# A second engine fetches one tile in 64 of a gather by single rows

**Profiler page.** One profiled execution on the slowest core, in us unless ns is written; L12 is line 12 of the kernel. 1 busy time (PEld: TensorE's weight loads), 2 busy tenths in 40 slices (PEclk: granted clock), 3 DMA queues, 4 the chain that ended last, 5 costly groups with the idle time before them and its releaser, 6 DMA issues.

```text
span 10898.1 us, 169011 instructions
## 1 busy us (share of the span) xinstructions
PE 6063.0 (56%) x33212; PEld 5077.9 (47%) x33212; DVE 4546.7 (42%) x11039; ACT 2102.0 (19%) x5704; POOL 7772.3 (71%) x8227
## 2 busy tenths in 40 slices
PE   3555555535555555877777775344444455555556
PEld 2444444434444544666666664333333333333334
DVE  4444444413333333888888885122222222222222
ACT  1000000000000001666666663000000001111111
POOL 4777777677777775766666665777777767777775
PEclk8666666656666665888888886555655556656655
DMA  4111111122222221211111111111111111111111
GB/s 53 30 32 30 31 31 31 29 53 59 60 59 60 59 60 42 43 41 41 41 41 41 41 41 29 29 29 29 29 30 29 29 30 34 35 34 34 34 35 38
DMA packets 600927, 424.95 MB, mean 39 GB/s; under 512 B 425325, under 2 KB 468401, under 8 KB 600193
## 3 DMA queue, kind: packets, MB, share of 16 engines
q0 software_dynamic: 262912, 350.68, 15.2%
q1 hardware_dynamic: 324273, 64.68, 3.1%
q10 hardware_dynamic: 13008, 3.28, 0.2%
HBM read 386.43 MB, written 31.54 MB: 38 GB/s over the span
## 4 chain that ended last, share of the span: by engine, by line
POOL 51%; issue 24%; DVE 10%; PE 9%; ACT 3%; DVEq 1%; DMA 1%; POOLq 0%; SPq 0%; ACTq 0%
POOL ringS L861 26%; POOL srcI L861 12%; POOL dstI L861 12%; PE psA L1211 7%; ACT onehot L1148 2%; PE psD L1211 1%; DVE prod L1575 1%; PE psB L1211 1%; DVEq L2165 1%; DVE psB L1575 1%; DVE onehot L1575 1%; DVE work L1575 1%; DVE vecs L1575 1%; DVE vecA L1575 1%; DVE psB L1753 1%
## 5 line engine op out<-in xcount | busy, mean ns | idle before, releaser
L861 POOL DMA_INDIRECT ringS<-tab_h,ixS x3328 | 3143.1, 944 | 1254.6 <-issue 1033.1
L1575 DVE TENSOR_TENSOR acc<-acc,psA 64x128 f32 (+2 forms) x1040 | 293.8, 282 | 4136.2 <-PE psA L1211 4020.5
L1211 PE MATMUL psA<-onehot,msg 128*64 128x128 f32 x6656 | 1425.2, 404 | 1056.0 <-DVE onehot L1575 733.9
L1211 PE MATMUL psA<-onehot,ringS 128*65 128x128 f32 (+2 forms) x4992 | 1114.0, 415 | 1586.8 <-DVE onehot L1575 858.3
L861 POOL DMA_INDIRECT srcI<-tab_h,ixS x1664 | 1571.7, 945 | 507.4 <-issue 506.8
L1211 PEld LDWEIGHTS psA<-onehot,msg 128*64 128x64 f32 x6656 | 1285.3, 216 | 1312.6 <-issue 1310.7
L861 POOL DMA_INDIRECT dstI<-tab_h,ixS x1560 | 1473.4, 944 | 475.7 <-issue 475.4
L1211 PEld LDWEIGHTS psA<-onehot,ringS 128*65 128x65 f32 (+2 forms) x4992 | 1023.0, 257 | 1655.1 <-issue 1655.0
L1575 DVE TENSOR_TENSOR onehot<-psD,rel 128x1024 f32<-128x1024 f32 x832 | 1015.2, 1220 | 249.9 <-issue 249.9
L861 POOL DMA_INDIRECT ringS<-tab_sheaf,ixS x832 | 791.7, 952 | 459.0 <-issue 238.8
L1211 PE MATMUL psA<-onehot,srcI 128*65 128x128 f32 (+2 forms) x2496 | 559.2, 417 | 766.1 <-DVE onehot L1575 538.7
(11 more groups left out here) (253 smaller groups left out, 8252.3 us busy)
## 6 DMA issues: line engine op xcount, KB each, us to landing
side<-tab_h SPq DMA_DIRECT2D x9984, 0.2 KB
ringS<-tab_h,ixS POOLq DMA_INDIRECT x3328
side<-tab_h SPq DMA_DIRECT2D x3328, 0.5 KB
srcI<-tab_h,ixS POOLq DMA_INDIRECT x1664
dstI<-tab_h,ixS POOLq DMA_INDIRECT x1560
ringS<-tab_sheaf,ixS POOLq DMA_INDIRECT x832
attr<-in_edge_attr SPq DMA_DIRECT2D x207, 64.0 KB
srcI<-tab_sheaf,ixS POOLq DMA_INDIRECT x416
```

The source lines that it names most:

```text
L861: pool.indirect_dma_start(slot, None, table[:, :], bass.IndirectOffsetOnAxis(ap=index, axis=0))\
L1211: return nc.tensor.matmul(out_, lhsT, rhs, start=start, stop=stop)
L1575: return v.tensor_tensor(out_, a, b, op)
```

**Old kernel.**

- time, median of 3 runs: 10899.2 us (10898.38 to 10900.62)
- profiled execution: time, span: 10899.94 us, 10898.1 us
- GpSimd busy: 7772.3 us (71%)
- TensorE busy: 6063.0 us (56%)
- VectorE busy: 4546.7 us (42%)
- ScalarE busy: 2102.0 us (19%)
- chain that ended last: POOL 51%, issue 24%, DVE 10%, PE 9%, ACT 3%

**Computes.**

```python
h = relu(layernorm(x)); x = x + sage(h)        # two SAGE convolutions, h[src] summed by dst, 64 and 128 wide
h = relu(layernorm(x)); x = x + sheaf(h)       # messages from both ends of an edge, summed
h = relu(layernorm(x)); x = x + linear(h)      # x = [h[tgt], h[src]-h[tgt]], summed by tgt
h = relu(layernorm(x)); x = x + gin(h)         # relu(h[src] + edge_attr @ W_edge), summed by dst, then an MLP
# x: (12500, 64) f32; src, dst: 212500 edges, sorted by dst; edge_attr: (212500, 16)
```

**Change tried.** In SAGE0, SAGE1 and LINEAR the 63rd tile of each octet is fetched by single rows too, by ScalarE into a new tile `above`, through a second index table `tab_above`; GpSimd gathers 62 tiles of such an octet. In the first octet of SAGE0 GpSimd gathers all 64 tiles and nobody fetches by rows. The 128 row DMAs of an octet are split into blocks of 32 that stand between the pieces of ScalarE's node work; an octet's first block waits until TensorE has used `above` of the octet before, and TensorE waits for all 128 rows ahead of the octet's last group.

```diff
-                        for t in range(UT - (k in BESIDE and s == OCT - 1)):
+                        apart = 0 if s < OCT - 1 or (k == SAGE0 and e.first()) else (k in BESIDE) + (k in ABOVE)
+                        for t in range(UT - apart):
...
+                def fetch(k, e, first, last):
+
+                    table, width = {SAGE0: (tab_h0, C), SAGE1: (tab_h1, HID), LINEAR: (tab_h3, C)}[k]
+                    for p in range(first, last, 32):
+                        half_, at_ = divmod(p, P // 2)
+                        if p == 0:
+                            held(act, act_turns, (summed[1], Group(e.u, e.c + OCT - 1).pairs(NPAIR * k - 2)))
+                        if at_ == 0:
+                            held(act, act_turns, (above_index[half_], e.numbered(ABOVE, k)))
+                        _, rows_ = nc.values_load_multi_w_load_instructions(aboveI[:, p:p + 32], engines=[act.engine])
+                        for r, row in enumerate(rows_):
+                            act.dma_start(above[p + r:p + r + 1, 0:width], table[bass.ds(row, 1), 0:width])\
+                                .then_inc(above_in[k][half_], 16)
+                        if at_ + 32 == P // 2:
+                            above_indices(half_, bass.ds(e.octet(1, 1), 1))
...
-                def rows1(j):
+                def rows1(j, some):
                     stage(1, j, C + 1, C, octet_sums(SAGE0, j))
-                    keep_h1(j, B)
+                    some(0, 32)
+                    relu_rows(1, j, B)
+                    some(32, 96)
+                    put(1, j, "hid_T", hT[:, chunk(j)], turnP, "hid_T_copied")
+                    some(96, 128)
...
             def sheaf_rows(j, B, then_stage, some=lambda first, last: None):   # SAGE1's node work
                 relu_rows(2, j, B)
                 put(2, j, "hid_T", stA[:, :], turnP, "hid_T_copied")
                 std(2, j)
+                some(0, 32)
                 put(2, j, "ln_T", stA[0:C, :], turnP[0:C, :], "ln_T_copied")
                 put(2, j, "xf_T", xfT[0:C, :], mixA[0:C, :], "xf_T_copied")
                 put(2, j, "table_mm", B.rows[:, :, C:C + 3 * H], blocks(mixB, P)[:, :, C:C + 3 * H], "table_act")
+                some(32, 64)
                 hidden(j + 1, P)
                 parameters(j + 1, 0, parN, 2 * UB)
                 norms(j + 1, 2 * UB)
+                some(64, 128)
                 if then_stage:
                     then_stage()
                 put(2, j, "loop_T", acc[0:C, chunk(j)], turnP[0:C, :], "loop_T_copied")
...
+                def rows4(j, some):
                     stage(4, j, C, C, octet_sums(LINEAR, j))
-                    keep_h4(j)
+                    some(0, 32)
+                    std(4, j)
+                    some(32, 96)
+                    put(4, j, "ln_T", acc[0:C, chunk(j)], turnP[0:C, :], "ln_T_copied")
+                    some(96, 128)
...
                     if apart:
+                        held(pe, pe_turns, *((side_in[k][half_], e.fetched(k)) for half_ in range(2)))
+                    others = {UT - 1: side} if apart else {}
+                    if apart and k in ABOVE:
+                        held(pe, pe_turns, *((above_in[k][half_], e.fetched(k)) for half_ in range(2)))
+                        others[UT - 2] = above
```

More of the change, by code:

```diff
@@ L28 @@
 BESIDE = (SAGE0, SAGE1, LINEAR, GIN)
+ABOVE = (SAGE0, SAGE1, LINEAR)
 class Chain:
@@ L107, in gnn_kernel @@
         tab_side = nc.dram_tensor("tab_side", (NOCT + 1, P), I32, kind="Internal").ap()
+        tab_above = nc.dram_tensor("tab_above", (NOCT + 1, P), I32, kind="Internal").ap()
         tab_src = nc.dram_tensor("tab_src", (P, (NG + 4) * UT), I32, kind="Internal").ap()
@@ L196, in gnn_kernel @@
         negp = sb("negp", [P, 1])
-        sideI = sb("sideI", [1, P], I32)
+        rowsI = sb("rowsI", [33, P], I32)
+        sideI, aboveI = rowsI[0:1, :], rowsI[32:33, :]
         side = sb("side", [P, HID])
+        above = sb("above", [P, HID])
         onesB = sb("onesB", [1, P], BF16)
@@ L305, in gnn_kernel @@
         attr_in = pair("attr_in")
+        above_index = pair("above_index")
+        above_in = {k: pair(f"above_in{k}") for k in ABOVE}
         side_stored, side_index = sem("side_stored"), pair("side_index")
@@ L393, in octets @@
         def octets(eng, visit, finish, enter=None):
-            with eng.Fori(0, LEAD) as u:
+            for s in range(OCT):
+                visit(Group(0, s), None)
+            with eng.Fori(0, LEAD - 1) as u:
                 for s in range(OCT):
-                    visit(Group(u, s), None)
+                    visit(Group(u, OCT + s), None)
             with eng.Fori(0, CI) as u:
@@ L450, in scaled, with first @@
                 return self.u * per + const
+            def first(self):
+                return isinstance(self.u, int) and self.u * OCT + self.c < OCT
             def index(self):
@@ L471, in landed_by, with fetched, numbered @@
             def landed_by(self, k, r, turns):
-                of = [16 * UT * 2 - 16 * (r == 3 and pass_ in BESIDE) for pass_ in range(k + 1)]
-                return self.octet(of[k], NOCT * sum(of[:k]) + (0, 16 * UT, of[k])[turns])
+                fewer = [16 * (r == 3) * ((pass_ in BESIDE) + (pass_ in ABOVE)) for pass_ in range(k + 1)]
+                of = [16 * UT * 2 - n for n in fewer]
+                whole = k == SAGE0 and self.first()
+                if whole:
+                    return (0, 16 * UT, 16 * UT * 2)[turns]
+                return self.octet(of[k], NOCT * sum(of[:k]) + fewer[0] + (0, 16 * UT, of[k])[turns])
+            def fetched(self, k):
+                return self.octet(16 * P // 2, 16 * P // 2 * (k != SAGE0))
+            def numbered(self, passes, k):
+                return self.octet(16, 16 * (1 + NOCT * passes.index(k) - 1))
             def landed(self, k):
@@ L752, in beside @@
                         if at_ == 0:
-                            held(sp, sp_turns, (side_index[half_], e.octet(16, 16 * (1 + NOCT * BESIDE.index(k)))))
+                            held(sp, sp_turns, (side_index[half_], e.numbered(BESIDE, k)))
                         n = min(32, last - p)
@@ L775, in octet @@
                                     refill(k, e)
-                                if k in BESIDE and not each:
+                                if k in BESIDE and not each and not (k == SAGE0 and e.first()):
                                     beside(k, e, 0, P // 2)
@@ L803, in sorted_ @@
                     sp.dma_start(ixS[k][:, :], tab_src[:, k * 4 * UT:(k + 1) * 4 * UT]).then_inc(index_ready[k], 16)
-                last_of = tab_src[:, 0:NG * UT].rearrange("p (q t) -> p q t", t=OCT * UT)[:, :, OCT * UT - 1]
-                sp.dma_start(tab_side[0:NOCT, :].rearrange("q p -> p q"), last_of).then_inc(side_stored, 16)
-                sp.dma_start(tab_side[NOCT:NOCT + 1, :].rearrange("q p -> p q"), last_of[:, 0:1]).then_inc(side_stored, 16)
+                for n, t in ((1, tab_side), (2, tab_above)):
+                    of = tab_src[:, 0:NG * UT].rearrange("p (q t) -> p q t", t=OCT * UT)[:, :, OCT * UT - n]
+                    sp.dma_start(t[0:NOCT, :].rearrange("q p -> p q"), of).then_inc(side_stored, 16)
+                    sp.dma_start(t[NOCT:NOCT + 1, :].rearrange("q p -> p q"), of[:, 0:1]).then_inc(side_stored, 16)
                 spread_rows()
-                sp.wait_ge(side_stored, 32)
+                sp.wait_ge(side_stored, 64)
                 for k in range(2):
-                    side_indices(k, slice(0, 1))
+                    side_indices(k, slice(1, 2))
                 for k in range(2):
@@ L833, in sorted_ @@
                 for k in range(2):
-                    sp.wait_ge(side_index[k], 16 * (1 + NOCT * len(BESIDE)))
+                    sp.wait_ge(side_index[k], 16 * NOCT * len(BESIDE))
             by_windows(sp, spread, sorted_)
@@ L989, in keep_h1, with sheaf_rows @@
                 put(1, j, "hid_T", hT[:, chunk(j)], turnP, "hid_T_copied")
-            def sheaf_rows(j, B, then_stage):
+            def sheaf_rows(j, B, then_stage, some=lambda first, last: None):
                 relu_rows(2, j, B)
@@ L1111, in nodes, with above_indices @@
                         body(j)
-                def rows1(j):
-                    stage(1, j, C + 1, C, octet_sums(SAGE0, j))
-                    keep_h1(j, B)
-                nodes(rows1)
+                def above_indices(half_, row):
+                    part = slice(half_ * (P // 2), (half_ + 1) * (P // 2))
+                    act.dma_start(aboveI[:, part], tab_above[row, part]).then_inc(above_index[half_], 16)
+                def fetch(k, e, first, last):
[12 more added lines that the diff above has]
+                            above_indices(half_, bass.ds(e.octet(1, 1), 1))
@@ new lines, in fetching @@
+                def fetching(k, body):
+                    if k != SAGE0:
+                        fetch(k, Group(0, 0), 0, P)
+                    with act.Fori(0, LEAD - 1) as u:
```

(47 more changed lines are left out.)

**Forecast.** GpSimd's gathers were taken to set the pace, with ScalarE's row issues overrunning SAGE1's node work: 10899 - 62 + 530 = about 11365 us. It predicted 11360 us, with 8 chances in 10 for 11050 to 11580.

**Effect.** Run time went up by 4.9%.

The changed kernel takes 11427.26 us (median of 4 runs, 11418.97 to 11442.86) against 10898.79 us before (median of 4): ratio 1.0487, 95% interval 1.0472 to 1.0502, slower. The profiled execution took 11442.86 us with a span of 11441.0 us.

A forecast was written before the change was run, and what follows sets the result against it.

The forecast's parts named there:

- ScalarE issues a row as slowly as SyncE: Row fetches on ScalarE: 0.45 us a row, as on SyncE, so 128 rows hold ScalarE for 57 us of each octet.
- The octet of SAGE1: SAGE1's octets with node work: row issues don't fit ScalarE's chain of waits, so each lasts about 102 us against 78.6.
- Its landmarks: ScalarE's program in a SAGE1 octet: root of variance after 30 us, table 49, second 32 rows 63.5, norms 69.5, last row 98.
- wait until its last rows had landed and been summed: End of a SAGE1 octet: 3 to 4 us for landing and last sums; the next can't begin its fetch earlier.
- GpSimd sets the pace, the other engines have room, and so SAGE0 keeps its saving: Changed passes: one gather every 1.25 us sets the pace; in SAGE0 57 us of rows fit into 77 us.
- instead of 95: SAGE0, SAGE1 and LINEAR: 76 gathers removed at 1.25 us save 95 us if nothing else comes to set the pace.
- +530 us for SAGE1: SAGE1: 23 octets with node work lose 23 us each against 78.6, some 530 us.
- -30 for SAGE0: SAGE0: 24 gathers fewer net at 1.25 us each, part of the 62 us saved in the two 64-wide passes.
- -32 for LINEAR: LINEAR: 26 gathers fewer at 1.25 us each, part of the 62 us saved in the two 64-wide passes.

**Why the prediction was right about SAGE1 and wrong about SAGE0.**

The main cause of the measured 528 us is that ScalarE's row issues in the 128-wide SAGE1 pass stand in the chain of its node work, and lengthen an octet there (64 tiles of 128 edges; 23 of the 26 octets of a pass carry node work) from 79 to 103 us. In the chain of waits, followed back through SAGE1 from 4100 to 2300 us, GpSimd's gathers had 69% before; after the change ScalarE's row issues and index loads have 41%. With SAGE1 alone gathered as before, the kernel took 10890.5 us in place of 11427; with SAGE1's rows issued but used and waited for by nobody, it still took 11315.1 us.

**ScalarE issues a row as slowly as SyncE: right.** The prediction took 0.45 us a row from SyncE. ScalarE's DMA instruction lasts 0.222 us in the median, SyncE's 0.227; with registers and index loads 64 rows took 29.8 us on ScalarE.

**The octet of SAGE1: right, 102 us forecast, 103.3 measured.** Its landmarks were forecast at 30, 49, 63.5, 69.5 and 98 us from the octet's start for the root of the variance, the table, the end of the second 32 rows, the norms and the last row; from 3584.4 they came at 26.8, 47.4, 62.2, 68.2 and 97.9. That the last agrees so closely is partly luck: the root came 3 us early, and the way from there to the last row took 71 us where 68 had been added up. A forecast of this kind only walks along one engine's program and puts the new work between its old waits: where the work is shorter than the wait, it adds nothing, and where it is longer, it adds the rest. The first two blocks of 32 rows mostly lie in old waits of 12.7 and about 11 us; the 64 rows behind the norms stretch 17 us of waiting to 35 and bring most of the loss.

**Which end of the issue time hurts.** The prediction had each octet wait until its last rows had landed and been summed. With the rows issued but not used, octets fell from 103.1 to 97.6 us on average, and before they took 79.0. So TensorE's wait for the rows is worth 5.5 us, and 18.6 us come because ScalarE's own next pieces stand behind the issues. Sending the last 64 rows as one DMA, with the same bytes and the same wait, took the kernel to 11022.9 us; moving 32 rows into an earlier gap took it to 11133.7 us with every row still issued. Issue time and its place decide, not traffic. The Trainium skill, page "DMA: Bandwidth & Descriptors", section "Rules for kernel authors", says that spreading DMAs over SP, ACT and GpSimd does not help bandwidth and only saves a sequencer's issue time. The trace agrees in LINEAR, where 26 gathers fewer on GpSimd gave 31 us, and shows the reverse side in SAGE1: 1.25 us of one gather on GpSimd were turned into 59 us of issuing on ScalarE for one tile.

**GpSimd sets the pace, the other engines have room, and so SAGE0 keeps its saving: wrong.** The prediction read 401 gathers in 500 us as GpSimd's limit, took the other engines' low busy time (TensorE 257 of 500 us) for room, and gave each removed gather 1.25 us, some 30 us for SAGE0. SAGE0 became 14 us longer.

First, its start: SyncE now writes the second index table, whose issues held it from 93.6 to 109.1 us. Its stores for ScalarE's set-up copies came later, the first of these copies at 127.0 us in place of 114.4, and TensorE's first sums at 157.6 us in place of 146.3. GpSimd's fifth group needs the place of the first in the ring, and GpSimd stood 31.1 us ahead of it in place of 20.2. The first octet with node work began at 365.1 us in place of 356.1: 9 of the 14 us. The other 5 lie in a few octets with ScalarE's rows, the longest 81.3 us; with no rows fetched no octet of SAGE0 with node work took over 78.5 us.

Second, with the node work the other engines need as much as GpSimd: an octet of SAGE0 on ScalarE, with 62 gathers, lasted as long as with 63 before, 78.5 us. Two octet starts before, then two after:

```profile
2005.86 0.63 ACT L912 ACTIVATE stH<-hT 64x512 f32 x1 [51.93 <-DVE acc L1575]
...
2084.38 0.63 ACT L912 ACTIVATE stH<-hT 64x512 f32 x1 [51.87 <-DVE acc L1575]
...
2019.92 0.63 ACT L937 ACTIVATE stH<-hT 64x512 f32 x1 [30.80 <-DVE acc L1660]
...
2098.43 0.63 ACT L937 ACTIVATE stH<-hT 64x512 f32 x1 [30.80 <-DVE acc L1660]
```

The chain of waits, followed back through SAGE0 from 1300 to 400 us, was nothing but GpSimd's gathers and the issue time between them before. After the change VectorE's compares and one-hot matrices and TensorE's sums and counts stand in it, and no gather. Its shares by line, before and after:

```profile
by line: POOL ringS L861 38.4%; issue 25.1%; POOL srcI L861 18.2%; POOL dstI L861 18.0%; POOLq L366 0.2%; POOLq L903 0.2%; POOLq L365 0.1%
...
by line: PE psA L1292 36.1%; issue 15.2%; DVE work L1660 13.4%; DVE onehot L1660 11.7%; PE psD L1292 7.1%; DVEq L2251 5.3%; PE psB L1292 5.3%; PE psC L1292 2.0%; DVEq L1660 1.1%; DVE srcI L1660 1.0%; DVE hist L1660 0.6%; DVE lnS L2000 0.2%;
```

Two limits stood side by side at 78.5 us, and a full GpSimd hid the other. With the 76 gathers removed and no rows fetched at all, the kernel took 10872.7 us, 27 us less than before instead of 95, although the late start and 10 us more in SHEAF are in that as well. In SAGE0 GpSimd's lead was given back in the wait for the next table, 54 us in place of 36, and SAGE1 kept 15 us of 32. Only LINEAR gave what the sum said, 31 us of 32; there gathers and their issue still make up 99.7% of the chain from 7400 to 8300 us after the change.

**The sum.** The forecast was +530 us for SAGE1, -30 for SAGE0 and -32 for LINEAR. The profiled execution shows +548, +14 and -31, and +11 in SHEAF, which the change doesn't touch. The misses of 18, 44, 1 and 11 us all lie on one side, and the median came out 67 us above the forecast. SHEAF came out 6 to 12 us longer in all five other profiled variants too; why was not tried and stays open.

**What to carry to other kernels.**

Before work is moved to an engine that is idle most of the time, look at where its idle time stands: an engine with 19% busy time can have no gap that is long enough (in SAGE1 the longest waits ahead of a piece were 11 to 17 us, and 64 rows took 30), and work between two pieces of a chain of waits costs what it exceeds the wait by, once per round. Put such work into the longest waits, in blocks that fit, and count the issue time of small DMAs as that work.

And when the busiest engine is relieved, ask what the octet would last without it: in two of three passes here the second chain was within 1 us of the first, so the kernel with the gathers removed and nothing put in their place gained 27 us, not 95.

**What the runs showed of the hardware.**

Writing one index table of 26 x 128 single words by DMAs whose access pattern transposes it held SyncE's queue for microseconds, and the second such table for longer (the kernel after, timeline of SyncE; the first pair of lines is the old table, the second the new):

```profile
89.92 0.69 SPq L830 DMA_DIRECT2D tab_side<-tab_src  x1
90.66 2.93 SPq L831 DMA_DIRECT2D tab_side<-tab_src  x1
93.64 1.39 SPq L830 DMA_DIRECT2D tab_above<-tab_src  x1
95.06 14.01 SPq L831 DMA_DIRECT2D tab_above<-tab_src  x1
```

The last of them is a single row of 128 words, and its issue took 14.01 us behind the others, against 2.93 for the same DMA of the first table.

In the gaps that ScalarE's rows open on TensorE its granted clock is lower too. Busy time and granted clock (PEclk, the number behind the five engines) of the stretch around the copies behind the first 32 rows, before and after, and of the last 64 rows after:

```profile
3584.00:3588.00 4.00, 2.29 (x11) 1.25 (x10) 1.23 (x1) 1.18 (x2) 3.08 (x4) 0.93 0.22 59
...
3626.00:3630.00 4.00, 2.32 (x4) 0.70 (x5) 0.00 (x0) 1.18 (x2) 3.02 (x4) 0.50 0.17 51
...
3654.00:3683.00 29.00, 3.75 (x16) 3.49 (x16) 6.40 (x18) 0.00 (x0) 9.10 (x10) 0.50 0.09 26
```

Behind 4.3 us of idling, at the lower level of 1.2 GHz, the two matmuls between the node copies took 1.94 us, where the same pair took 1.04 us before, 0.86 us after its predecessors. For this pair that is 0.9 us an octet, a small part of the loss; what the clock costs in the rest of the octet was not measured.
